# A causal attention softmax whose row maximum and exponentials are cut into pieces

## What was changed

The mask no longer precedes the whole reduction: the maximum of all columns but the last 128 is taken first, then the mask is added, the last 128 columns are reduced by themselves, and the two maxima are combined. Semaphore waits take the place of the drains. The exponentials are computed in pieces of up to 512 columns, each with its own sum; the transposes of a piece wait for that piece alone, and the sums are added by a further reduction. The staging buffers become four.

```diff
--- before.py
+++ after.py
@@ -361,8 +361,8 @@
     dv_a2b = em.cnt["DV"]
     attT = q_sb
     P_row = xln_s
-    pstage = [scrv(16384, 128, BF16), scrv(16640, 128, BF16)]
-    ostage = scrv(16896, 128, BF16)
+    pstage = [scrv(16384 + 256 * i, 128, BF16) for i in range(4)]
+    ostage = scrv(17408, 128, BF16)
     ps_sc = PS[:, 0:2048]
     ps_pt2 = [ps_bank(4).bitcast(BF16)[:, 0:128], ps_bank(5).bitcast(BF16)[:, 0:128]]
     ps_oa = PS[:, 6 * 512: 6 * 512 + 128]
@@ -372,7 +372,7 @@
     sc_guard = 0
     prow_guard = 0
     ppt_guard = [0, 0]
-    pstage_guard = [0, 0]
+    pstage_guard = [0, 0, 0, 0]
     oa_guard = 0
     ost_guard = 0
     psot_guard = 0
@@ -400,30 +400,46 @@
                       wait=wt, inc=inc, tag=f"sc_{hq}_{qt}_{c}")
                 c += w
             t_sc = em.cnt["PE"]
-            em.on("vector", lambda v, nk=nk: v.tensor_tensor(
+            if qt > 0:
+                em.on("vector", lambda v, ncols=ncols: v.reduce_max(stat[:, 8:9], ps_sc[:, 0:ncols - 128], AX.X),
+                      wait=[("PE", t_sc)], tag=f"mxa_{hq}_{qt}")
+            t_msk = em.on("vector", lambda v, nk=nk: v.tensor_tensor(
                 ps_sc[:, (nk - 1) * 128: nk * 128], ps_sc[:, (nk - 1) * 128: nk * 128], maskd[:], A.add),
-                  wait=[("PE", t_sc)], tag=f"msk_{hq}_{qt}")
-            em.drain("vector")
-            em.on("vector", lambda v, ncols=ncols: v.reduce_max(stat[:, 8:9], ps_sc[:, 0:ncols], AX.X),
-                  tag=f"mx_{hq}_{qt}")
-            em.drain("vector")
+                  wait=[("PE", t_sc)] if qt == 0 else (), inc=("DV", 1), tag=f"msk_{hq}_{qt}")
+            t_mxd = em.on("vector", lambda v, nk=nk: v.reduce_max(stat[:, 7:8], ps_sc[:, (nk - 1) * 128: nk * 128], AX.X),
+                  wait=[("DV", t_msk)], inc=("DV", 1), tag=f"mxd_{hq}_{qt}")
+            if qt > 0:
+                t_mxc = em.on("vector", lambda v: v.tensor_tensor(stat[:, 8:9], stat[:, 8:9], stat[:, 7:8], A.max),
+                      wait=[("DV", t_mxd)], inc=("DV", 1), tag=f"mxc_{hq}_{qt}")
+            else:
+                t_mxc = em.on("vector", lambda v: v.tensor_copy(stat[:, 8:9], stat[:, 7:8]),
+                      wait=[("DV", t_mxd)], inc=("DV", 1))
             t_bias = em.on("vector", lambda v: v.tensor_scalar(stat[:, 9:10], stat[:, 8:9], -SM_SCALE,
-                                                               None, A.mult), inc=("DV", 1))
-            wt_exp = [("DV", t_bias)]
-            if prow_guard:
-                wt_exp.append(("PE", prow_guard))
-            t_exp = em.on("scalar", lambda s, ncols=ncols: s.activation(
-                out=P_row[:, 0:ncols], in_=ps_sc[:, 0:ncols], func=AF.Exp, bias=stat[:, 9:10],
-                scale=smsc_ap, accum_out=stat[:, 10:11]), wait=wt_exp, inc=("AC", 1), tag=f"exp_{hq}_{qt}")
-            sc_guard = t_exp
-            em.on("vector", lambda v: v.reciprocal(stat[:, 11:12], stat[:, 10:11]),
-                  wait=[("AC", t_exp)])
-            em.drain("vector")
+                                                               None, A.mult), wait=[("DV", t_mxc)], inc=("DV", 1))
+            nch = (ncols + 511) // 512
+            t_exp_ch = []
+            c = 0
+            for ci2 in range(nch):
+                w = min(512, ncols - c)
+                wt_exp = [("DV", t_bias)]
+                if ci2 == 0 and prow_guard:
+                    wt_exp.append(("PE", prow_guard))
+                t_e = em.on("scalar", lambda s, c=c, w=w, ci2=ci2: s.activation(
+                    out=P_row[:, c:c + w], in_=ps_sc[:, c:c + w], func=AF.Exp, bias=stat[:, 9:10],
+                    scale=smsc_ap, accum_out=stat[:, 10 + ci2:11 + ci2]), wait=wt_exp, inc=("AC", 1),
+                      tag=f"exp_{hq}_{qt}_{ci2}")
+                t_exp_ch.append(t_e)
+                c += w
+            sc_guard = t_exp_ch[-1]
+            t_sum = em.on("vector", lambda v, nch=nch: v.tensor_reduce(stat[:, 14:15], stat[:, 10:10 + nch], AX.X, A.add),
+                  wait=[("AC", sc_guard)], inc=("DV", 1), tag=f"sum_{hq}_{qt}")
+            t_rs = em.on("vector", lambda v: v.reciprocal(stat[:, 15:16], stat[:, 14:15]),
+                  wait=[("DV", t_sum)], inc=("DV", 1))
             t_mm = 0
             t_tp_last = 0
             for kt in range(nk):
                 par = kt % 2
-                wt = [("AC", t_exp)]
+                wt = [("AC", t_exp_ch[kt // 4])]
                 if ppt_guard[par]:
                     wt.append(("DV", ppt_guard[par]))
                 t_tp = em.on("tensor", lambda t, kt=kt, par=par: t.transpose(
@@ -431,23 +447,23 @@
                       wait=wt, inc=("PE", 1), tag=f"ptp_{hq}_{qt}_{kt}")
                 t_tp_last = t_tp
                 wt2 = [("PE", t_tp)]
-                if pstage_guard[par]:
-                    wt2.append(("PE", pstage_guard[par]))
-                t_cp = em.on("vector", lambda v, par=par: v.tensor_copy(pstage[par], ps_pt2[par]),
+                if pstage_guard[kt % 4]:
+                    wt2.append(("PE", pstage_guard[kt % 4]))
+                t_cp = em.on("vector", lambda v, par=par, kt=kt: v.tensor_copy(pstage[kt % 4], ps_pt2[par]),
                              wait=wt2, inc=("DV", 1))
                 ppt_guard[par] = t_cp
                 wtm = [("DV", t_cp)]
                 if kt == 0 and oa_guard:
                     wtm.append(("DV", oa_guard))
-                t_mm = em.on("tensor", lambda t, kt=kt, par=par, g=g, nk=nk: t.matmul(
-                    ps_oa, pstage[par], v_sb[:, kt * 512 + g * 128: kt * 512 + (g + 1) * 128],
+                t_mm = em.on("tensor", lambda t, kt=kt, g=g, nk=nk: t.matmul(
+                    ps_oa, pstage[kt % 4], v_sb[:, kt * 512 + g * 128: kt * 512 + (g + 1) * 128],
                     start=(kt == 0), stop=(kt == nk - 1)), wait=wtm, inc=("PE", 1), tag=f"vm_{hq}_{qt}_{kt}")
-                pstage_guard[par] = t_mm
+                pstage_guard[kt % 4] = t_mm
             prow_guard = t_tp_last
-            wt3 = [("PE", t_mm)]
+            wt3 = [("PE", t_mm), ("DV", t_rs)]
             if ost_guard:
                 wt3.append(("PE", ost_guard))
-            t_ev = em.on("vector", lambda v: v.tensor_scalar(ostage, ps_oa, stat[:, 11:12], None, A.mult),
+            t_ev = em.on("vector", lambda v: v.tensor_scalar(ostage, ps_oa, stat[:, 15:16], None, A.mult),
                          wait=wt3, inc=("DV", 1), tag=f"oev_{hq}_{qt}")
             oa_guard = t_ev
             wt4 = [("DV", t_ev)]
```

## What the kernel has to compute

```python
scores = jnp.einsum('bgrqd,bgkd->bgrqk', qg, k) * scale
causal = jnp.tril(jnp.ones((s, s), bool))
scores = jnp.where(causal, scores, jnp.finfo(scores.dtype).min)
probs = jax.nn.softmax(scores.astype(jnp.float32), axis=-1).astype(q.dtype)
out = jnp.einsum('bgrqk,bgkd->bgrqd', probs, v)
```

## Where the time went without the edit

| | |
|---|---|
| time, median of 2 runs | 13128.39 us (12882.31 and 13374.48) |
| profiled execution, its own time | 12958.3 us |
| its span on the slowest core | 12956.8 us |
| TensorE matmuls busy | 7940.4 us (61%) |
| VectorE busy | 5894.4 us (45%) |
| ScalarE busy | 3215.2 us (25%) |
| attention, from 2400 to 3400 us: busy in these 1000 us | TensorE 393.92, VectorE 314.05, ScalarE 96.34 us |
| granted TensorE clock in that stretch | 0.50 |

### One profiled run, no edit

How to read it: one execution, slowest core, us unless ns; L and a number is a source line. 1 busy time by engine, 2 the same in 40 slices (tenths; PEclk the granted TensorE clock), 3 DMA queues, 4 the chain that set the end, 5 groups by cost and what they waited for, 6 DMA issues and landing times.

```text
span 12956.8 us, 104777 instructions; the slowest of 8 cores (12752.6 to 12956.8 us)
## 1 busy us (share of the span) xinstructions
PE 7940.4 (61%) x34752; PEld 3512.2 (27%) x34752; DVE 5894.4 (45%) x10080; ACT 3215.2 (25%) x3044; POOL 89.1 (1%) x102
## 2 busy tenths in 40 slices
PE   4732334343433345388888888888884777667772
PEld 2521111111111112133333333333332333223331
DVE  4155333333333333555655555655554555455531
ACT  1000010001000000244444444444443233233310
POOL 0000000000000000000000000000000000000000
PEclk9865555555555568599999999999997888888886
DMA  2100000000000014212112112111111222322225
GB/s 68 23 7 0 0 0 0 0 0 0 0 0 0 0 41 99 64 36 44 36 35 44 36 35 44 36 39 42 36 41 36 69 72 68 78 68 66 71 69 185
DMA packets 504955, 516.06 MB, mean 40 GB/s; under 512 B 10240, under 2 KB 444672, under 8 KB 494208
## 3 DMA queue, kind: packets, MB, share of 16 engines
q1 hardware_dynamic: 392032, 387.06, 9.8%
q0 software_dynamic: 112416, 122.30, 6.7%
HBM read 514.17 MB, written 117.44 MB: 49 GB/s over the span
## 4 chain that ended last, share of the span: by engine, by line
PE 43%; DVE 18%; ACT 14%; issue 13%; DMA 9%; DVEq 2%; SPq 1%; ACTq 0%; POOL 0%; POOLq 0%
PE PS L782 20%; PE PS L902 7%; PE PS L442 4%; PE PS L429 4%; DVE scr L436 4%; DMA R<-uby 4%; PE PS L238 3%; ACT scr L415 3%; DVE stat L407 3%; DMA scr<-intTh 2%; ACT scr L634 2%; DVE scr L686 2%; ACT scr L639 2%; PE PS L398 2%; ACT scr L637 2%
## 5 line engine op out<-in xcount | busy, mean ns | idle before, releaser
L782 PE MATMUL PS<-R 128*128 128x512 bf16 x16384 | 3709.0, 390 | 793.6 <-ACT scr L789 681.6
L902 PE MATMUL PS<-R,scr 128*128 128x512 bf16 x8192 | 1938.6, 402 | 997.7 <-DVE R L919 593.7
L782 PEld LDWEIGHTS PS<-R 128*128 128x128 bf16 x16384 | 1631.9, 100 | 2870.5 <-issue 1056.0
L677 DVE SCALAR_TENSOR_TENSOR scr<-scr 128x1024 bf16<-128x1024 bf16 x768 | 940.9, 1225 | 1554.4 <-ACT scr L639 794.2
L902 PEld LDWEIGHTS PS<-R,scr 128*128 128x128 bf16 x8192 | 832.8, 102 | 2103.5 <-issue 1247.7
L442 PE MATMUL PS<-R,scr 128*128 128x128 bf16 x2176 | 573.9, 264 | 1041.7 <-DVE scr L436 1041.7
L436 DVE COPY scr<-PS 128x128 bf16<-128x128 bf16 x2176 | 488.5, 225 | 1548.5 <-PE PS L429 1548.5
L429 PE MATMUL PS<-ident,scr 128*128 128x128 bf16 x2176 | 577.5, 265 | 971.6 <-ACT scr L415 965.8
L415 ACT ACTIVATE scr<-PS,stat,consN 128x128 bf16<-128x128 f32 (+15 forms) x256 | 322.2, 1259 | 3208.8 <-DVE stat L410 3208.8
L631 ACT ACTIVATE scr<-scr,consN 128x1024 bf16<-128x1024 uint8 x384 | 438.3, 1141 | 2624.5 <-DVE scr L653 2624.5
L679 DVE SCALAR_TENSOR_TENSOR scr<-scr,R 128x1024 bf16<-128x1024 bf16 x768 | 935.5, 1218 | 0.0
(11 more groups left out here) (93 smaller groups left out, 3990.6 us busy)
## 6 DMA issues: line engine op xcount, KB each, us to landing
scr<-intTh SPq DMA_DIRECT2D x128, 1024.0 KB, 6.0
intTh<-scr SPq DMA_DIRECT2D x128, 512.0 KB, 2.6
scr<-x2h SPq DMA_DIRECT2D x32, 1024.0 KB, 5.5
R<-gsc POOLq DMA_DIRECT2D x32, 1024.0 KB, 15.0
R<-usc POOLq DMA_DIRECT2D x32, 1024.0 KB, 22.5
R<-dsc POOLq DMA_DIRECT2D x16, 2048.0 KB, 15.9
scr<-x SPq DMA_DIRECT2D x16, 1024.0 KB, 6.0
scr<-x SPq DMA_DIRECT2D x32, 512.0 KB, 5.2
```

What stands on the lines that cost most here:

```text
L677: tvals[(uu, "A")] = em.on("vector", lambda vv, tm=tm: vv.scalar_tensor_tensor(tm[1], tm[2], 2.0, tm[1], A.mult, A.add), wait=wtb, inc=("D ...
L782: em.on("tensor", lambda t, pst=pst, tc=tc, lhs=lhs, rhs=rhs, kk=kk: t.matmul(pst[:, tc * 512:(tc + 1) * 512], lhs, rhs, start=(kk == 0), ...
L902: em.on("tensor", lambda t, tpd=tpd, i=i, h2=h2, p=p, tpp=tpp, sub=sub: t.matmul(ps_d[tpd][:, h2 * 512:(h2 + 1) * 512], ist[tpp][:, i * 25 ...
```

## On the chip

The kernel now needs 1.7% more time.

The kernel became slower: the ratio of its time to that of the kernel before is 1.0171 (95% interval 1.0132 to 1.021). What is left lies between 13084.36 and 13156.47 us for the changed kernel, and is 12882.31, 12894.93 and 12988.48 us for the kernel before.

A forecast was written before the change was run, and what follows sets the result against it. The prediction took each attention tile's serial chain, with no engine full, as the bound. To 12,920 us it added 294 us (125 us maximum, 169 us exponentials), giving 13,210 us, range 13,040 to 13,400 us.

The forecast's parts named there:

- A serial chain of small operations, paid 256 times: Attention stage: no engine is full, each query tile of each head is one serial chain, and any lengthening is paid 256 times.
- The sum blocks the copies: Attention, VectorE in order: the new sum waits for the last piece before the first copy, so early copies gain nothing.
- The price of a piece: Exponentials on ScalarE: 0.35 us fixed plus 0.09 us accumulator read, 24 additional pieces per head, 16 heads, 169 us.
- overlap of consecutive pieces: Exponentials on ScalarE: the pieces' fixed part overlaps, only 125 us remain, 13,050 us; chance of within 2% 0.41.
- "No change" at the first copy: Before a tile's first copy: sum, gap and reciprocal replace the wait for the first transpose (0.62 us), no change.
- The maximum: Mask and maximum on VectorE: shorter reduction, but second reduction, combining operation and semaphore gaps add about 0.5 us per tile, 125 us.
- Four staging buffers: Transposes and copies in attention: four buffers change nothing, as TensorE still alternates transpose and matmul in order.

## Afterwards

### Why the prediction was right in kind and too large in size

**The cause, stated outright.** The change made attention 219 us longer (3573.9 to 3793.2 us), as much as the whole slowdown of 1.71%. Of this, 99 us are the split maximum (alone in the kernel before: 3673.1 us) and 118 us the pieces with their sum and the four staging buffers (the changed kernel with the single maximum of before: 3691.8 us). The pieces cost time rather than give it because the new sum, which waits for the last piece, stands ahead of the first copy in VectorE's list. With the sum moved behind a copy and nothing else changed, attention fell from 3793.2 to 3560.2 us. That is 113 us less than with the split maximum alone: the cut into pieces (with its four staging buffers) does pay once the sum is out of the way.

**A serial chain of small operations, paid 256 times: right.** The prediction said that no engine is full in attention and that whatever lengthens a tile's chain is paid 256 times. The 219 us lie in that stage, at an unchanged clock of 0.50, and are made up of tenths of a microsecond per tile.

**The sum blocks the copies: right, and shown.** The prediction said that the early transposes would gain nothing, because VectorE runs in order. In the changed kernel's widest tile the transpose of the first piece ends at 3972.78 us and its copy starts at 3975.00 us, behind the sum. Moving the sum gave back 233 us.

**The price of a piece: the mis-sized term, and the step that failed.** The prediction took 0.35 us of fixed time per piece from single instructions (0.779 us for 512 columns, 2.06 us for 2048), added 0.09 us for the accumulator's read, and so came to 0.44 us for each of 384 further pieces, 169 us. In the changed kernel pieces follow one another every 0.76 us, less than the 0.78 us that one lasts, although a read of 0.19 us stands between them: the read runs under the end of its piece, and the next piece begins under the read. Three further pieces cost 1.01 us, 0.335 us each, 129 us in all; ScalarE's busy time over the whole program grew by 128.5 us. The 0.09 us that sticks out behind a single instruction doesn't add to the pitch. The prediction had named an overlap of consecutive pieces as the way to end not slower than 2%, but let it take either all of the fixed time or none of it; it takes about a quarter of the 0.44 us. The Trainium skill, page "ScalarE: Activation LUTs", section "What ACT_TABLE_LOAD costs", says that back-to-back ACTIVATEs overlap by about 93 ns. This trace agrees in size, with an accumulator read in between: the second piece begins at 3972.16 us, 0.10 us before the read ahead of it ends at 3972.26 us. Taking the page's figure off the 0.44 us, an estimate of the term would have been 384 x 0.35, 134 us.

**"No change" at the first copy: wrong by 33 us.** The sum, a gap and the reciprocal were to take as long as the wait for the first transpose. In the widest tile the copy came 0.45 us after the last read and not 0.62 us, as the transpose was long done. At 0.17 us in the 192 tiles with two or more pieces that is 33 us to the good (32 us when every tile is read).

**The maximum: right mechanism, 0.5 us where 0.39 us was measured.** The prediction added the second reduction, the combining operation, one more dependent gap and semaphore waits of 0.10 us in place of the drains. The three gaps behind a semaphore were 0.11, 0.10 and 0.11 us, close to that. But the mask, which no longer has a wait or a drain ahead of it, starts at 3970.03 us, 0.09 us before the long reduction ends at 3970.12 us. So 99 us stand in place of 125.

**A term left out: 18 us.** The scaling at a tile's end got a second semaphore to wait for, one that had long been reached. From the value matmul's end to the scaling it was 0.11 us before (4028.86 to 4028.97) and 0.19 us after (3990.65 to 3990.84). About 0.07 us in 256 tiles is 18 us (19 us when every tile is read). The rows of the kernel before:

```profile
4028.60 0.26 PE L442 MATMUL PS<-R,scr 128*128 128x128 bf16 x1 [0.48 <-DVE scr L436]
4028.97 0.35 DVE L450 TENSOR_SCALAR scr<-PS,stat 128x128 bf16<-128x128 f32 x1 [0.52 <-PE PS L442]
```

and of the changed kernel:

```profile
3990.39 0.26 PE L458 MATMUL PS<-R,scr 128*128 128x128 bf16 x1 [0.48 <-DVE scr L452]
3990.84 0.35 DVE L466 TENSOR_SCALAR scr<-PS,stat 128x128 bf16<-128x128 f32 x1 [0.59 <-PE PS L458]
```

**The sum.** Maximum 102, pieces 129, first copy -33 and second wait 18 make 216 us by the widest tile's rows, against 294 predicted and 219 measured. Read in every tile on core 7 and added up, the four are 98, 129, -32 and 19 us, together 214; 5 us stay open. So the prediction had the pieces 40, the first copy 32 and the maximum 27 us too high, and missed 19 us the other way. It gave slower by over 2% the largest chance; the ratio of 1.0171 (1.0132 to 1.021) lies mostly within 2%. The predicted sum stood at 2.3%; with the piece's price right it would have been 254 us, 2.0%, and with the first copy right as well 222 us, 1.7%. The measured times, 13084 to 13156 us, are below the predicted 13,210 us.

**Four staging buffers: not measured alone.** The prediction said that they change nothing, since TensorE alternates transpose and matmul in order. They are in the 118 us of the pieces, and the four terms above leave 5 us of 219 over for them and everything else. The step of the copies is 0.97 us before (4037.38 to 4038.35 us) and after (3976.35 to 3977.32 us).

### What to carry to other kernels

Cutting an operation to let its consumer start early pays only if nothing ahead of that consumer, in its own engine's list, waits for the last piece: the same cut with the sum moved behind a copy was 233 us shorter. Where the chain is serial, further small operations with waits are paid in every tile, here 0.39 us for a maximum taken in two parts. To price consecutive pieces on one engine, use their pitch where a trace has one, not the duration of a single instruction plus its tail.

### What the runs showed of the hardware

- A second wait, for a semaphore that had long been reached, delayed an operation that had just been released by its first: the idle time ahead of the tile's final scaling was 0.52 us with the wait for the value matmul alone (before, and with the split maximum alone) and 0.59 us with a wait for VectorE's own reciprocal listed behind it (changed, and with the pieces alone). The other order of the two was not run. These are the timeline's rows, first of the split maximum alone:

```profile
2389.30 0.35 DVE L457 TENSOR_SCALAR scr<-PS,stat 128x128 bf16<-128x128 f32 x1 [0.52 <-PE PS L449]
```

and of the pieces alone:

```profile
2389.23 0.35 DVE L459 TENSOR_SCALAR scr<-PS,stat 128x128 bf16<-128x128 f32 x1 [0.59 <-PE PS L451]
```

- Between two dependent VectorE operations an explicit drain left 0.07 us (mask to reduction, before), a semaphore of the engine's own 0.10 to 0.11 us (after). The Trainium skill, page "VectorE: DVE Perf Modes", section "The DRAIN you can't avoid", reports that a semaphore after each of a chain of copies costs nothing extra. On these other, small operations it wasn't free: the wait cost 0.03 to 0.04 us more than a drain, and more still against no wait at all (next point).
- With neither, the next VectorE operation began 0.09 us before the recorded end of the one ahead of it (the mask behind the long reduction, L404 to L406). The first copy began 0.06 us before the reciprocal's end (L436 to L452), although it waits for TensorE's semaphore: that wait, reached 2.2 us earlier, cost nothing that shows.
